# Reordering the index and vector preparation of a four-layer conditioned sequence kernel, and moving the first residual of its last layers

**Trace summary.** The page is one execution under the profiler, slowest core; times in us unless marked ns, Lnnn a source line. Parts: engine busy times, 40 slices in busy tenths (PEclk is TensorE's granted clock), DMA queues, the critical chain, the costliest instruction groups (busy, mean ns, idle before and its releaser), DMA issues.

```text
span 152.0 us, 5074 instructions
## 1 busy us (share of the span) xinstructions
PE 142.6 (94%) x1633; PEld 130.7 (86%) x1633; DVE 111.0 (73%) x534; ACT 100.4 (66%) x309; POOL 96.3 (63%) x199
## 2 busy tenths in 40 slices
PE   6889999999999999999999999999998999999940
PEld 3479999999999999998999999999776778898930
DVE  0778278787878888787987989874245877788970
ACT  3034296686786968869687787866648886668720
POOL 4262155977778878878778777433236667778752
PEclk9965559999999999999999999999999999999995
DMA  4649386799989899798988767830000000212133
GB/s 74 261 122 330 130 285 209 263 310 307 363 277 274 277 271 305 236 275 284 259 293 266 267 210 236 286 111 4 0 4 4 4 4 2 75 71 73 69 138 138
DMA packets 18157, 28.00 MB, mean 184 GB/s; under 512 B 6426, under 2 KB 6867, under 8 KB 18131
## 3 DMA queue, kind: packets, MB, share of 16 engines
q1 hardware_dynamic: 16076, 21.90, 44.8%
q0 software_dynamic: 1584, 5.24, 11.2%
q10 hardware_dynamic: 470, 0.53, 1.1%
HBM read 25.02 MB, written 2.65 MB: 182 GB/s over the span
## 4 chain that ended last, share of the span: by engine, by line
PE 81%; DVE 5%; DMA 4%; issue 3%; POOL 2%; ACT 2%; POOLq 1%; SPq 1%; DVEq 0%; ACTq 0%
PE bank L870 22%; PE bank L884 22%; PE bank L1019 4%; DMA wi<-in_l_w 4%; PE bank L858 3%; PE bank L1064 3%; PE bank L892 3%; PE bank L879 3%; PE bank L801 2%; PE bank L1010 2%; PE bank L1029 2%; PE bank L843 2%; ACT y L462 2%; PE bank L881 1%; POOL out L324 1%
## 5 line engine op out<-in xcount | busy, mean ns | idle before, releaser
L417 ACT ACTIVATE hT<-bank,vecW 128x128 f32<-128x128 f32 x152 | 43.4, 374 | 3.6 <-PE bank L870 3.5
L870 PE MATMUL bank<-xT,wi 128*128 128x128 f32 x304 | 42.5, 285 | 0.2 <-DMA wi<-in_l_w 0.2
L884 PE MATMUL bank<-wo,hT 128*128 128x128 f32 x304 | 42.5, 283 | 0.0
L870 PEld LDWEIGHTS bank<-xT,wi 128*128 128x128 f32 x304 | 38.6, 199 | 0.5 <-DMA wi<-in_l_w 0.4
L884 PEld LDWEIGHTS bank<-wo,hT 128*128 128x128 f32 x304 | 37.4, 194 | 0.5
L276 POOL TENSOR_TENSOR gsv<-Zp,phalf 64x1 f32<-64x1 f32 x32 | 22.8, 713 | 18.5 <-DVE Zp L642 18.3
L404 ACT ACTIVATE x1T<-bank,vecW 128x128 f32 x38 | 17.5, 461 | 18.4 <-PE bank L892 18.3
L288 POOL TENSOR_TENSOR rstd<-ve,mhalf 128x1 f32<-128x1 f32 x38 | 21.0, 552 | 3.2
L608 DVE SCALAR_TENSOR_TENSOR xr<-xg,tr,xr 128x128 f32<-128x128 f32 x40 | 16.6, 426 | 0.8 <-ACT xr L365 0.8
L657 DVE TENSOR_SCALAR y<-bank,mv,rstd 128x128 f32<-128x128 f32 x38 | 15.1, 397 | 0.6 <-POOL rstd L288 0.6
L311 POOL TENSOR_TENSOR ln2s<-ln2s,mhalf 128x4 f32<-128x4 f32 x8 | 8.2, 1024 | 10.5 <-DVE ln2s L750 10.5
(11 more groups left out here) (214 smaller groups left out, 268.5 us busy)
## 6 DMA issues: line engine op xcount, KB each, us to landing
wi<-in_l_w SPq DMA_DIRECT2D x38, 256.0 KB, 3.9
wo<-in_l_w SPq DMA_DIRECT2D x38, 256.0 KB, 3.4
prm<-in_params SPq DMA_DIRECT2D x1, 852.5 KB, 6.1
dw_by_batch<-dG SPq DMA_DIRECT2D x1, 512.0 KB, 5.2
dW<-dw_by_batch SPq DMA_DIRECT2D x4, 128.0 KB, 4.5
cst<-in_const_f ACTq DMA_DIRECT2D x1, 193.5 KB, 6.1
cst<-in_const_f ACTq DMA_DIRECT2D x1, 182.0 KB, 2.6
xg<-in_x,gi POOLq DMA_INDIRECT x10, 4.4
```

Source lines behind the costliest of these rows:

```text
L417: act.activation(hT[:, w % 2, c * NP:(c + 1) * NP], half(w, c), ACT.Gelu, bias=vecW[:, c, w:w + 1]).then_inc(s["gelu_done"], 1)
L870: last = mm(half(w, c), wi[:, w % NWI, c * D:(c + 1) * D], xT[:, w, :], start=True, stop=True)
L884: last = mm(OT[w % 3][:, 0:NP], hT[:, w % 2, c * NP:(c + 1) * NP], wo[:, w % NWI, c * D:(c + 1) * D], start=False, stop=(c == IC - 1))
```

**Timings so far.**

| | before |
|---|---|
| time, median of 3 | 154.24 us (153.79 to 154.37) |
| time of the profiled execution | 153.78 us |
| its span | 152.0 us |
| mean granted TensorE clock | 0.945 of full speed |
| TensorE busy | 142.6 us (94% of the span) |
| VectorE busy | 111.0 us (73%) |
| ScalarE busy | 100.4 us (66%) |
| GpSimd busy | 96.3 us (63%) |

**Reference program.**

```python
# x (128, 32, 128)
# layer 0: rotate the four features of each group by theta and phi of the sequence
out = stack([x0*ct + x1*st, -x0*st + x1*ct, x2*cp + x3*sp, -x2*sp + x3*cp])
# layer 1: one of 8 experts by sequence, Wi[e] (128, 512), Wo[e] (512, 128)
h = gelu(x @ Wi[e] + bi[e]);  r = h @ Wo[e] + bo[e] + x
x = layernorm(r) * gamma[e] + beta[e]
# layer 2: adapter of width 32, one of 16 domains by sequence
hid = gelu(x @ down_W.T + down_b)
hid = hid @ expert_W[d].T + expert_b[d] + domain_emb[d]
x = layernorm(hid @ up_W.T + up_b + x) * ln_gamma + ln_beta
# layer 3: Gram-Schmidt of U and V, a gate from the pooled tokens
basis = gram_schmidt(U) @ gram_schmidt(V).T
response = ((x @ basis) @ basis.T[:, :32]) @ resp_w.T + resp_b + safety_bias
out = x + sigmoid(gate(mean(x))) * sigmoid(safety) * response
```

**Change tried.**

- Head, VectorE: the test that builds `place_t` is cut in two halves with an increment each; `place` and the negated sines come ahead of the window masks `ohw`; `gi` is computed one column at a time from two banks; the expansion of the slot vectors (`slots_of`) comes ahead of `ew_i` and `cw_i`.
- Head, TensorE: one `keep_warm` matmul in place of two. All `keep_busy` calls between the small products go; the matmul in `keep_busy` is now one bf16 matmul of 512 columns in place of one f32 matmul of 128, and two of these stand between `x_turn(0)` and `to_hidden(0)`. The product behind `tr` (`slot_mm`) comes ahead of the one behind `ew_i`. `by_order` and the Gram products come ahead of `x_turn(0)`.
- Rotation: ScalarE signals after each half of `xr`, and VectorE's first two additions wait for the first half alone. GpSimd clears three tiles ahead of its wait for the constants.
- Last layers: `residual(0)` moves from step t = -1 to t = -2, and the five `post` products with their ScalarE copies move from steps -2 to 2 to steps -1 to 3.

```diff
             pool.memset(of_last[:, :, :], 0.0)
-            pool.wait_ge(s["ld_const"], 16)
-            pool.tensor_copy(ang[:, 12:13], const("row")).then_inc(s["row_done"], 1)
             pool.memset(brow3[:, :, :], 0.0)
...
             pool.memset(rb3[:, :], 0.0).then_inc(s["pad_zero"], 1)
+            pool.wait_ge(s["ld_const"], 16)
+            pool.tensor_copy(ang[:, 12:13], const("row")).then_inc(s["row_done"], 1)
...
-                pool.wait_ge(s["gi_done"], 1 if k < KA else 2)
+                pool.wait_ge(s["gi_done"], min(k, KA) + 1)
                 pool.indirect_dma_start(xg[:, k, :], None, x_rows,
...
                 after(act, "xT_mm", k - 1)
-                act.activation(parts4(xr, k % 2)[:, :, 0:2], parts4(xg, k)[:, :, 0:2], ACT.Copy, scale=tr[:, k, 4:5])
+                act.activation(parts4(xr, k % 2)[:, :, 0:2], parts4(xg, k)[:, :, 0:2], ACT.Copy, scale=tr[:, k, 4:5])\
+                   .then_inc(s["rot_a"], 1)
                 act.activation(parts4(xr, k % 2)[:, :, 2:4], parts4(xg, k)[:, :, 2:4], ACT.Copy, scale=tr[:, k, 5:6])\
...
                     hidden(t + 2)
-                if t <= 2:
-                    copies(t + 3)
                 if t < 1:
                     to_order(W - 1 + t)
+                if -1 <= t <= 3:
+                    copies(t + 2)
                 if t >= 4:
...
+            def slots_of():
+
+                dve.wait_ge(s["ld_const2"], 16)
+                dve.wait_ge(s["slot_mm"], 1)
+                for tile, rows_, m in ((of_slot, NP, "in_block"), (of_last, NSB - NP, "in_last")):
+                    v = bk[1][0:rows_, 0:7] if m == "in_block" else bk[1][0:rows_, 7:14]
+                    dve.tensor_tensor(tile[0:rows_, :, :], v.rearrange("p (o c) -> p o c", o=1).broadcast_to([rows_, NB, 7]),
+                                      const(m, rows_).rearrange("p (k o) -> p k o", o=1).broadcast_to([rows_, NB, 7]), ALU.mult)\
+                       .then_inc(s["of_slot_done"], 1)
+
...
-            n = KA * WB * Q
-            dve.tensor_scalar(place_t[:, :, :], const("slots")[:, 0:n].rearrange("p (n o) -> p n o", o=1).broadcast_to([B, n, SO]),
-                              at[:, 0:1], at[:, 1:2], ALU.subtract, ALU.is_equal).then_inc(s["place_done"], 1)
+            for k in range(KA):
+                n = slice(k * WB * Q, (k + 1) * WB * Q)
+                dve.tensor_scalar(place_t[:, n, :],
+                                  const("slots")[:, n].rearrange("p (n o) -> p n o", o=1).broadcast_to([B, WB * Q, SO]),
+                                  at[:, 0:1], at[:, 1:2], ALU.subtract, ALU.is_equal).then_inc(s["place_done"], 1)
             dve.wait_ge(s["ang_d"], 1)
...
             dve.tensor_tensor(cnt[:, 3:4], cnt[:, 2:3], cnt[:, 1:2], ALU.add).then_inc(s["end_done"], 1)
-            dve.tensor_tensor(base[:, 2:3], base[:, 1:2], base[:, 0:1], ALU.subtract).then_inc(s["base_done"], 1)
             dve.wait_ge(s["ang_d"], 2)
             dve.tensor_scalar(ang[:, 6:8], ang[:, 2:4], float(3.14159265358979 / 2), None, ALU.add).then_inc(s["ang_e"], 1)
+            dve.tensor_scalar(place[:, :], const("slots"), at[:, 0:1], at[:, 1:2], ALU.subtract, ALU.is_equal)\
+               .then_inc(s["place_done"], 1)
             dve.wait_ge(s["gi_mm"], 1)
-            dve.tensor_scalar(gi[:, 0:KA], bk[3][:, 0:KA], const("octet"), None, ALU.add).then_inc(s["gi_done"], 1)
+            dve.tensor_scalar(gi[:, 0:1], bk[3][:, 0:1], const("octet"), None, ALU.add).then_inc(s["gi_done"], 1)
+            dve.wait_ge(s["trig_done"], 1)
+            dve.tensor_scalar(ang[:, 6:8], ang[:, 8:10], -1.0, None, ALU.mult).then_inc(s["nst_done"], 1)
+            dve.wait_ge(s["gi_mm"], 2)
+            dve.tensor_scalar(gi[:, 1:2], bk[7][:, 0:1], const("octet"), None, ALU.add).then_inc(s["gi_done"], 1)
+            dve.tensor_tensor(base[:, 2:3], base[:, 1:2], base[:, 0:1], ALU.subtract).then_inc(s["base_done"], 1)
             dve.tensor_scalar(ohw[:, 0, :], const("windows", E3), cnt[:, 2:3], None, ALU.is_ge)
...
             dve.tensor_tensor(ohw[:, 0, :], ohw[:, 0, :], ohw[:, 1, :], ALU.mult).then_inc(s["ohw_done"], 1)
-            dve.tensor_scalar(place[:, :], const("slots"), at[:, 0:1], at[:, 1:2], ALU.subtract, ALU.is_equal)\
-               .then_inc(s["place_done"], 1)
-            dve.wait_ge(s["trig_done"], 1)
-            dve.tensor_scalar(ang[:, 6:8], ang[:, 8:10], -1.0, None, ALU.mult).then_inc(s["nst_done"], 1)
+            slots_of()
             dve.wait_ge(s["ld_const2"], 16)
...
                                      ALU.add).then_inc(s["ew_done"], 1)
-            dve.wait_ge(s["slot_mm"], 1)
-            for tile, rows_, m in ((of_slot, NP, "in_block"), (of_last, NSB - NP, "in_last")):
-                v = bk[1][0:rows_, 0:7] if m == "in_block" else bk[1][0:rows_, 7:14]
-                dve.tensor_tensor(tile[0:rows_, :, :], v.rearrange("p (o c) -> p o c", o=1).broadcast_to([rows_, NB, 7]),
-                                  const(m, rows_).rearrange("p (k o) -> p k o", o=1).broadcast_to([rows_, NB, 7]), ALU.mult)\
-                   .then_inc(s["of_slot_done"], 1)
             dve.tensor_scalar(order[:, :], const("slots")[:, 0:B], at[:, 0:1], at[:, 2:3], ALU.subtract,
...
                 o, i_, c = ((0, 1, 2), (1, 0, 0), (2, 3, 3), (3, 2, 1))[r]
-                dve.wait_ge(s["rot_a"], k + 1)
+                dve.wait_ge(s["rot_a"], 2 * k + r // 2 + 1)
                 dve.scalar_tensor_tensor(parts4(xr, k % 2)[:, :, o], parts4(xg, k)[:, :, i_], tr[:, k, c:c + 1],
...
                 for _ in range(n):
-                    mm(bk[0][:, 0:NP], zeros[:, 0:NP], zeros[:, 0:NP], start=True, stop=True)
+                    mm(bk[0][:, :], brow3[:, 0, :], brow3[:, 0:4, :].rearrange("p i n -> p (i n)"), start=True, stop=True)
             pe.wait_ge(s["zeros_done"], 1)
-            keep_warm(2)
+            keep_warm(1)
             pe.wait_ge(s["oh1_done"], 1)
...
             mm(bk[6][:, 0:2], oh1r[0:E1, :], base[0:E1, 0:2], start=True, stop=True).then_inc(s["at_mm"], 1)
-            keep_busy(2)
-
-            pe.wait_ge(s["place_done"], 1)
             for k in range(KA):
-                last = mm(bk[3][:, k:k + 1], place_t[:, k * WB * Q:(k + 1) * WB * Q, :].rearrange("p n o -> p (n o)"),
-                          const("row"), start=True, stop=True)
-            last.then_inc(s["gi_mm"], 1)
-            keep_busy(2)
+                pe.wait_ge(s["place_done"], k + 1)
+                mm((bk[3], bk[7])[k][:, 0:1], place_t[:, k * WB * Q:(k + 1) * WB * Q, :].rearrange("p n o -> p (n o)"),
+                   const("row"), start=True, stop=True).then_inc(s["gi_mm"], 1)
+            pe.wait_ge(s["row_done"], 1)
+            pe.wait_ge(s["place_done"], KA + 1)
+            pe.wait_ge(s["nst_done"], 1)
+            mm(bk[1][:, 0:7], place[:, 0:NP], ang[:, 6:13], start=True, stop=True)
+            mm(bk[1][0:NSB - NP, 7:14], place[:, NP:NSB], ang[:, 6:13], start=True, stop=True).then_inc(s["slot_mm"], 1)
             pe.wait_ge(s["ohw_done"], 1)
...
             mm(bk[5][0:1, 64:64 + WP], base[0:E1, 2:3], ohw[0:E1, 0, :], start=True, stop=True).then_inc(s["ew_mm"], 1)
-            pe.wait_ge(s["row_done"], 1)
-            pe.wait_ge(s["nst_done"], 1)
-            pe.wait_ge(s["place_done"], 2)
-            mm(bk[1][:, 0:7], place[:, 0:NP], ang[:, 6:13], start=True, stop=True)
-            mm(bk[1][0:NSB - NP, 7:14], place[:, NP:NSB], ang[:, 6:13], start=True, stop=True).then_inc(s["slot_mm"], 1)
-            keep_busy(1)
             pe.wait_ge(s["of_slot_done"], 2)
-            pe.wait_ge(s["pad_zero"], 1)
+            pe.wait_ge(s["pad_zero"], 2)
             mm(bk[2][:, 0:7 * NB], const("unfold"), of_slot[:, :, :].rearrange("p k c -> p (k c)"), start=True, stop=False)
...
                 .then_inc(s["tr_mm"], 1)
+
             pe.wait_ge(s["ld_prm"], 16)
...
             last.then_inc(s["vec_mm"], 1)
-            pe.wait_ge(s["gi_done"], 1)
-            for m in range(2):
-                last = mm(bk[3][A * m:A * m + A, 0:A], uv_s[:, m * A:(m + 1) * A], uv_s[:, m * A:(m + 1) * A], start=True, stop=True)
-            last.then_inc(s["gram_mm"], 1)
-            keep_busy(2)
+
+            def gram():
+
+                pe.wait_ge(s["gi_done"], 1)
+                for m in range(2):
+                    last = mm(bk[3][A * m:A * m + A, 0:A], uv_s[:, m * A:(m + 1) * A], uv_s[:, m * A:(m + 1) * A],
+                              start=True, stop=True)
+                last.then_inc(s["gram_mm"], 1)
...
                 after(pe, "xT_done", k)
+                if k == 0:
+                    pe.wait_ge(s["gi_done"], KA)
                 if k == 3:
...
+            by_order()
+            gram()
             x_turn(0)
-            by_order()
+            keep_busy(2)
             pe.wait_ge(s["tr_done"], 1)
-            pe.wait_ge(s["gi_done"], 2)
+            pe.wait_ge(s["gi_done"], KA + 1)
             for w in range(W + 1):
...
                     down(t + 2)
```

(8 more changed lines are left out.)

**Effect.** The kernel now needs 1.4% less time.

| | before | after |
|---|---|---|
| time, median | 154.01 us (153.68 to 154.37, 4 runs) | 151.84 us (151.48 to 152.34, 4 runs) |
| ratio after to before | | 0.9861, 95% interval 0.9822 to 0.9900 |
| profiled execution, its span | 153.78 us, 152.0 us | 151.74 us, 149.9 us |
| mean granted TensorE clock | 0.945 | 0.995 |
| TensorE busy | 142.6 us | 139.2 us |

The change made the kernel 2.2 us (1.4%) faster, about twice the 1.15 us that were forecast. Runs over 1.5% above the fastest of the same kernel are left out of every range and comparison here.

A forecast was written before the change was run, and what follows sets the result against it. TensorE was taken to set the time. A head lead of 0.9 us, worth 0.45 us if the clock's rise stays put, plus 0.7 us in the last layers made 1.15 us: 154.24 becomes 153.1 us, range 151.8 to 154.9.

The forecast's parts named there:

- TensorE sets the time, so a lead of the first window is worth its full size unless the clock takes it back: Whole kernel: the chain lies on TensorE, which hardly pauses after the head, so an earlier `to_hidden(0)` counts in full.
- The head's first sum: Ahead of the first window: 1.15 us of filler goes, 0.64 us for the now exposed `xT` copy comes; 0.5 us left.
- The head's second sum: Head: the product for `tr`, moved earlier and without its filler, gains an estimated 0.4 us more.
- If the clock rises at the same moment, 0.9 us of lead is worth 0.45 us: Head, at half clock until about 22.5 us: with an unmoved rise to full clock, 0.9 us of lead counts 0.45 us.
- The danger named on the other side: Head without fillers: rise 3.5 us later costs 1.75 us, giving 154.9 us; slower by over 0.5% had chance 0.15.
- The last layers, "0.7 us": Last layers: `up(0)` starts about 1 us earlier; `post` returns later as work, partly in TensorE's idle time; 0.7 us gained.
- The sum: Whole kernel: 0.45 us from the head plus 0.7 us from the last layers, 1.15 us faster.
- the term for the clock: Head: the clock's rise stays at about 22.5 us, so 0.9 us of lead at half clock is worth 0.45 us.

**Why the prediction was right in its direction and too small in its size.**

**The main cause.** The reordered head brings the windows of layer 1 forward, and nothing else is needed for the measured time. With the head changed and the last layers as before, the kernel took 151.86 us; with both changed, 151.84 us; before, 154.01 us. In the traces the first window starts at 16.39 us instead of 17.48 us, the third at 20.75 instead of 23.10 us, and the last layers at 104.48 instead of 106.16 us. Of the lead of 2.35 us at the third window, about 0.55 us is the earlier start, halved by the half clock, and about 1.8 us is the clock's rise, 3.7 us earlier (18.8 instead of 22.5 us); this split is an estimate from these four times.

**"TensorE sets the time, so a lead of the first window is worth its full size unless the clock takes it back": half right.** The lead did go through a TensorE that hardly pauses. The clock did not take it back but added to it, and the windows took a part of it: 2.35 us of lead at the third window were 1.68 us at the first product of the last layers. TensorE waited 0.9 us on the way for a window's weights, while the queue that loads them had stood 1.2 us behind a gather of another layer. In the changed kernel and five variants of it, whose third windows lay between 20.00 and 21.50 us, the last layers all began at 104.24 to 104.58 us, so in these traces an earlier third window bought next to nothing. In four of those six traces weights were waited for (0.6 to 1.6 us). In all six TensorE's weight loads also paused, 0.4 to 1.0 us in total (0.5 us before), for the normalized rows that VectorE writes. The gather ahead in the queue is not shown as the cause of the late weights: with `by_order` moved ahead in the kernel before, the queue had no such wait and TensorE still waited 1.8 us for weights, as that load was issued at 38.1 us and the window could start only at 45.1 us.

**The head's first sum, "fillers out, copy to `xT` in, leaves 0.5 us": wrong.** From the end of the products behind `vecW` to the first window it took 3.60 us instead of 3.50 us. The filler of 1.15 us was real. But the two wide matmuls took 0.85 us, where the sum had a wait of 0.64 us that hides them; the transposes took 1.05 us instead of 0.85 us, and `by_order`, on the chain in both kernels, 1.49 us instead of 1.24 us. These three make the 0.6 us that are missing, and the prediction had no term for the last two. Taking only the fillers out of the kernel before brought the first window from 17.48 to 16.63 us and the first product of the last layers forward by 0.8 us; moving only `by_order` ahead cost about 1 us (155.99 us, against 154.86 us with one warm-up matmul as the only change, whose first products are as slow). The two parts nearly cancel.

**The head's second sum, "the product for `tr` comes 0.4 us earlier": mis-sized.** It came 1.26 us earlier, at 9.02 instead of 10.28 us, first in the kernel before, then in the changed kernel:

```profile
10.28 0.63 PE L837 MATMUL bank<-of_slot,cst 128*128 128x70 f32 x2
```

```profile
9.02 0.70 PE L842 MATMUL bank<-of_slot,cst 128*128 128x70 f32 x2
```

Of this 0.50 us were there already at the index products (6.65 instead of 7.15 us); the other 0.76 us came with the new order and the fillers left out, for which the prediction had 0.4 us. The 0.50 us had no term at all. They come from the start of the head: the prediction did not count the GpSimd memsets, which had been listed as part of the change. They start at 1.92 us now instead of 3.54 us. Where they ran beside VectorE's first tests, those were slow; the timeline of the kernel before with `by_order` ahead, where the ids happened to arrive as early as in the changed kernel, shows it best (start us, us, engine, line, operation):

```profile
3.51 0.94 POOL L257 MEMSET brow<- 128x1024 bf16 x1
3.67 1.14 DVE L519 TENSOR_SCALAR oh1r<-e1r_i,cst 24x128 f32<-24x128 int32 x1
4.39 0.19 POOL L258 MEMSET in_group<- 128x128 bf16 x1
4.54 0.19 POOL L259 MEMSET rb<- 128x128 bf16 x1
```

And the changed kernel, with the memsets ahead:

```profile
1.92 0.95 POOL L255 MEMSET brow<- 128x1024 bf16 x1
...
3.65 0.26 DVE L530 TENSOR_SCALAR oh1r<-e1r_i,cst 24x128 f32<-24x128 int32 x1
```

The same test took 1.14 us beside the memsets and ended 0.08 us behind the last of them (4.81 against 4.73 us), and 0.26 us without them. TensorE's first product moved from 4.93 to 4.11 us; the second warm-up matmul had to go for this as well, for with it and the memsets ahead the first product still started at 4.88 us. Moving only the memsets, in the kernel before with one warm-up matmul, took the time from 154.86 to 154.17 us and its first window from 18.32 to 17.50 us. The Trainium skill, "SBUF — State Buffer", section "Who interferes with whom", says that VectorE and GpSimd share a pair of SBUF ports; that a VectorE instruction in one of its 2-port modes contends with GpSimd for it, and the one that comes second is blocked for the whole instruction; and that `tensor_scalar` can enter such a mode. The traces agree with a block: 1.14 against 0.26 us, with the end behind the last of three memsets. That the test ran in such a mode no run here shows.

**"If the clock rises at the same moment, 0.9 us of lead is worth 0.45 us": the step that failed most.** The rise did not stay at 22.5 us; it came at 18.8 us, and the lead of 1.09 us at the first window became 2.35 us at the third instead of being halved. The danger named on the other side, that fewer fillers would put the rise off, didn't come about: with only the fillers taken out of the kernel before, the rise came at 21.7 us and the third window at 22.26 us, both earlier. Which part of the change moved the rise is open. A second warm-up matmul in the changed kernel didn't move it back, nor did leaving out the wide matmuls (rise at 17.6 and 19.5 us). With `by_order` put back between the transposes and the first window, and the wide matmuls out, it came at 21.1 us; but with `by_order` moved out of that place in the kernel before, it still came 5.2 us behind the first window (24.6 us), against 5.0 us before. There, TensorE had been idle for 0.78 us ahead of the first window. Each trace is also a single sample: with the head of the changed kernel and the old last layers the rise came at 17.5 us, 1.4 us away from that of the changed kernel. For the time, this question matters less than it seems: the kernel whose rise came at 21.1 us started the last layers only 0.08 us later than the changed kernel, since the earlier ones then waited in the windows.

**The last layers, "0.7 us": right mechanism, too large.** Counted from the first down product, the first `up` product did start 1.0 us earlier. The second was only 0.5 us earlier, as the second `post` product (0.72 us) now stood ahead of it, the third 1.0 us again, the fourth 0.6 us and the fifth to the last 0.4 us. So the idle time did absorb the second `post` product, as the prediction said, and the gain was lost at the two `up` products behind that. 0.4 us were left in the trace (29.49 against 29.89 us), and putting this part back changed the median by 0.02 us.

**The sum.** 0.45 + 0.7 = 1.15 us were forecast. Measured in the traces: 1.68 us up to the last layers and 0.40 us in them, 2.08 us together, against 2.17 us between the medians. The direction held since both parts did bring forward TensorE's long, nearly unbroken stretch. The size was missed above all in the term for the clock: with the rise left at 22.5 us, the lead at the third window would have been about 0.55 us, near the 0.45 us of the forecast. The 0.45 us were near that by luck in part, as the stretch ahead of the first window gained nothing where 0.5 us were forecast, and the product for `tr` gained 1.26 us where 0.4 us were. The size also depends on the runs of the kernel before, which fall into two kinds, with medians of 153.78 and 155.08 us: the changed kernel is 1.9 us below the first and 3.2 us below the second.

**What to carry to other kernels.**

List every moved instruction of every engine before summing, the memsets of an idle engine too: a memset on GpSimd that overlapped VectorE's first operation held it for nearly 0.9 us; with one warm-up matmul that lay on the path to everything behind (154.86 against 154.17 us), with two the warm-up hid it. A lead gained in a head at half clock is neither halved nor kept by rule; read how long equal matmuls take in each trace, and forecast the clock's rise as a range of several us. And ask what feeds the long stretch behind the head: here a head 0.7 us better or 0.6 us worse ended at the same point, because the windows waited for their weights or for VectorE's normalized rows.

**What the runs showed of the hardware.**

- The recorded clock can be wrong from the start. In the changed kernel it reads 1.00 in the windows from 8 to 23 us, and its mean is 0.995, while the four matmuls of a window took 2.05 us at 16.4 us and 1.06 us at 20.75 us. Of the kernel before, the mean of 0.945 came with the faster runs: over 37 runs beside the experiments, 21 had a mean of 0.941 to 0.951 and a median of 153.78 us, 16 had one of 0.987 to 0.991 and a median of 155.08 us. In the two traces with the lower mean (the kernel before, and the same without fillers) TensorE reached full clock early, at 5.5 and 4.6 us (the two index products near 7.1 us took 0.61 us together instead of 0.85 us), fell back at 8.9 and 8.1 us, and only then was a half clock recorded. That the other runs with this mean did the same is inferred from the mean. The Trainium skill, "TensorE: Matmul & The Clock Gate", section "Seeing it yourself", warns that these clock records have been observed to be unreliable and are to be cross-checked; these traces agree, by the 2.05 us under a recorded 1.00.
- With one warm-up matmul in the kernel before, that lower mean, and so the early stretch, came in none of ten runs; with two, in 21 of 37. It was worth 1.1 us (against the 154.86 us with one) to 1.3 us there, but only 0.1 us in the kernel without fillers (153.62 us in 4 runs with the lower mean, 153.72 us in 6 without).
- VectorE's test of 24x128 took 0.51, 0.80, 0.97 and 1.14 us where it began at 4.31, 4.05, 3.85 and 3.67 us beside the same memsets. The later it began, the less it lost: it ended at 4.81 to 4.85 us each time.
